# FFN weights turned as pairs of int8 and unpacked by ScalarE, with the raw weights two blocks later

**Trace summary.** The page is one execution under the profiler, slowest core; times in us unless marked ns, Lnnn a source line. Parts: engine busy times, 40 slices in busy tenths (PEclk is TensorE's granted clock), DMA queues, the critical chain, the costliest instruction groups (busy, mean ns, idle before and its releaser), DMA issues.

```text
span 269.4 us, 5065 instructions; the slowest of 8 cores (266.8 to 269.4 us)
## 1 busy us (share of the span) xinstructions
PE 259.4 (96%) x1880; PEld 204.3 (76%) x1880; DVE 208.4 (77%) x534; ACT 131.9 (49%) x273; POOL 82.7 (31%) x129
## 2 busy tenths in 40 slices
PE   8798989999999999999999999999999999999995
PEld 6798989897787787878787878787878777545444
DVE  4234998999699779869895979698969898632594
ACT  2046456773764547253726363654457356521320
POOL 2025230242514232448334132425242702200250
PEclk9999999999999999999999999999999999999999
DMA  6999999999999999999999999999999998403301
GB/s 100 308 303 331 307 341 344 350 341 331 276 318 284 352 279 345 255 381 288 350 279 359 325 312 374 296 353 276 374 243 384 365 300 162 158 0 99 156 2 39
DMA packets 31047, 74.36 MB, mean 276 GB/s; under 512 B 19747, under 2 KB 20175, under 8 KB 24239
## 3 DMA queue, kind: packets, MB, share of 16 engines
q1 hardware_dynamic: 30727, 73.82, 90.7%
q0 software_dynamic: 144, 0.20, 0.2%
q10 hardware_dynamic: 152, 0.02, 0.0%
HBM read 69.33 MB, written 0.37 MB: 259 GB/s over the span
## 4 chain that ended last, share of the span: by engine, by line
PE 79%; DMA 9%; SPq 4%; DVE 3%; POOL 1%; issue 1%; ACT 1%; DVEq 0%; POOLq 0%; ACTq 0%
PE psG L1013 22%; PE psH L1013 20%; PE psO L1091 18%; DMA wq<-in_w 9%; PE psY L1063 6%; PE psS L1042 3%; PE psT L1054 3%; PE psH L1091 3%; SPq L295 1%; POOL gs L505 1%; PE psY L1178 1%; SPq L328 1%; SPq L325 1%; PE psS L1178 1%; PE psH L1236 1%
## 5 line engine op out<-in xcount | busy, mean ns | idle before, releaser
L1013 PE MATMUL psH<-hT,wq 128*128 128x128 f32 x576 | 67.5, 276 | 2.4 <-DMA wq<-in_w 2.4
L1013 PE MATMUL psG<-hT,wq 128*128 128x128 f32 x576 | 69.0, 278 | 0.0
L1013 PEld LDWEIGHTS psG<-hT,wq 128*128 128x128 f32 x576 | 65.7, 192 | 3.4 <-issue 3.2
L1013 PEld LDWEIGHTS psH<-hT,wq 128*128 128x128 f32 x576 | 65.7, 192 | 2.8 <-DMA wq<-in_w 1.4
L730 DVE SCALAR_TENSOR_TENSOR cv<-psH,cw,cv 128x127 f32<-128x127 f32 (+2 forms) x216 | 56.8, 337 | 2.2 <-ACT cv L518 2.2
L518 ACT ACTIVATE cv<-psH,cb,cw 128x128 f32<-128x128 f32 x72 | 27.1, 456 | 55.3 <-PE psH L1013 55.3
L1091 PE MATMUL psO<-wo,xn 128*128 128x512 f32 x112 | 51.1, 598 | 0.0
L745 DVE TENSOR_TENSOR_SCAN LM<-psS,keep_gt 128x512 f32<-128x512 f32 x32 | 37.2, 1202 | 0.0
L1091 PEld LDWEIGHTS psO<-wo,xn 128*128 128x128 f32 x112 | 20.1, 190 | 19.8 <-issue 14.0
L548 ACT ACTIVATE xn<-xg,ncol 128x128 f32<-128x128 f32 x64 | 20.3, 389 | 26.4 <-DVE xg L769 26.4
L398 POOL TENSOR_TENSOR sq<-sq 128x256 f32<-128x256 f32 x15 | 11.9, 792 | 66.9 <-ACT sq L554 66.9
(11 more groups left out here) (223 smaller groups left out, 253.7 us busy)
## 6 DMA issues: line engine op xcount, KB each, us to landing
wq<-in_w SPq DMA_DIRECT2D x36, 1024.0 KB, 14.4
wo<-out_w SPq DMA_DIRECT2D x16, 1024.0 KB, 13.6
raw<-w_gate_up SPq DMA_DIRECT2D x11, 512.0 KB, 15.8
raw<-w_down SPq DMA_DIRECT2D x4, 704.0 KB, 15.1
gu_s<-ws_dram SPq DMA_DIRECT2D x1, 1408.0 KB, 6.9
cwt<-cond_wt SPq DMA_DIRECT2D x4, 256.0 KB, 8.5
c2wt<-cond_wt SPq DMA_DIRECT2D x1, 1024.0 KB, 5.6
guT<-q_raw SPq DMA_TRANSPOSE x22, 14.1
```

Of the source, the lines that this page charges most:

```text
L1013: last = M(ps[:, t * P:(t + 1) * P], wq[i % W_SLOTS][:, k, t * P:(t + 1) * P], hT[:, k, :], start=k == 0, stop=k == KT - 1)
```

**Timings so far.**

| what | before |
|---|---|
| time, median of 3 runs (lowest to highest) | 271.57 us (271.15 to 272.73) |
| span of the profiled execution, slowest core | 269.4 us |
| TensorE busy | 259.4 us (96%) |
| VectorE busy | 208.4 us (77%) |
| ScalarE busy | 131.9 us (49%) |
| GpSimd busy | 82.7 us (31%) |
| DMA packets | 31047, of them 19747 under 512 B |
| bytes moved | 74.36 MB, mean 276 GB/s |
| DMA turns | 22 of `guT` (14.1 us to landing), 4 of `wdT` (9.8 us) |

**Task.**

```python
x = x + attn(cond(x))              # attn: in-projection, conv of 4 taps, Mamba-2 scan, gate, grouped norm, out-projection
x = x + ffn(cond2(x))

# ffn, with weights Wg, Wu [1376, 512] and Wd [512, 1376]
def _quant_w(W):
    ws = jnp.max(jnp.abs(W), axis=1, keepdims=True) / QMAX      # QMAX = 127
    ws = jnp.maximum(ws, 1e-08)
    Wq = jnp.clip(jnp.round(W / ws), -QMAX, QMAX)
    return (Wq, ws)
q, s = _quant_act(x)
gate = jnp.einsum('td,id->ti', q, Wgq) * s * wsg.T
up = jnp.einsum('td,id->ti', q, Wuq) * s * wsu.T
h = jax.nn.silu(gate) * up
q2, s2 = _quant_act(h)
out = jnp.einsum('ti,di->td', q2, Wdq) * s2 * wsd.T
```

**Modification.** The quantised weights are written as int8, two columns beside each other, so that a DMA turn of 2-byte elements moves pairs. One turn handles a whole unit. ScalarE then unpacks the pairs into bf16 `guT` and `wdT`. GpSimd writes the interleaved int8, and clears the second byte of the odd last down tile once. Raw unit u is loaded in block u of SyncE's loop (before: u - 2, with unit 0 among the first weights), reduced by VectorE in block u (before: u - 2), turned in block u + 4 and unpacked in block u + 4; the last four are unpacked in block 15 (three) and after the copy of `wsT` (one). The loads of `dcol` and `ncol` are moved behind `wq` 5.

```diff
             def turn_raw(u):
                 sy.wait_ge(raw_kept, u + 1)
-                if u < N_GU:
-                    for i in range(GU_UNIT):
-                        n = GU_UNIT * u + i
-                        sy.dma_start_transpose(guT[:, :, n * P:(n + 1) * P], q_raw[u % TURN_SLOTS][:, i * DM:(i + 1) * DM]
-                                               ).then_inc(turned[u % TURN_SLOTS], 16)
-                else:
-                    sy.dma_start_transpose(wdT[:, :, (u - N_GU) * P:(u - N_GU + 1) * P], q_raw[u % TURN_SLOTS][:]
-                                           ).then_inc(turned[u % TURN_SLOTS], 16)
+                need(sy, unpacked, u - TURN_SLOTS + 1)
+                pairs = GU_UNIT * DM // PAIR if u < N_GU else TURNED
+                sy.dma_start_transpose(pair_t[u % TURN_SLOTS][:, 0:pairs, :], q_raw[u % TURN_SLOTS][:, 0:pairs * P]
+                                       ).then_inc(turned[u % TURN_SLOTS], 16)
...
-                if i == 3:
-                    load_raw(0)
-                if i == 4:
-                    sy.dma_start(dcol[:], d_col).then_inc(par_loaded, 16)
-                    sy.dma_start(ncol[:], norm_col).then_inc(par_loaded, 16)
+            sy.dma_start(dcol[:], d_col).then_inc(par_loaded, 16)
+            sy.dma_start(ncol[:], norm_col).then_inc(par_loaded, 16)
             load_w(6)
             load_w(7)
-            load_raw(1)
             load_w(8)
             load_wo(0)
             for q in range(NQ):
-                if q < N_UNITS - 2:
-                    load_raw(q + 2)
-                if q >= 2:
-                    turn_raw(q - 2)
+                if q < N_UNITS:
+                    load_raw(q)
+                if q >= 4:
+                    turn_raw(q - 4)
...
-            turn_raw(N_UNITS - 1)
+            turn_raw(NQ - 4)
             sy.dma_start(rms_s[:], spread_of(rms_w).to_broadcast([P, DM])).then_inc(adapter_loaded, 16)
+            turn_raw(NQ - 3)
             sy.wait_ge(proj_done, NBC + 2 * NQ)
             sy.dma_start(c2wt[:, :, RL:], cond2_wt).then_inc(adapter_loaded, 16)
+            turn_raw(NQ - 2)
...
+            def unpack(u):
+                act.wait_ge(turned[u % TURN_SLOTS], 16 * (u // TURN_SLOTS + 1))
+                pairs = pair_t[u % TURN_SLOTS][:].rearrange("p t r -> p (t r)").bitcast(I8).rearrange(
+                    "p (t r j) -> p t j r", t=TURNED, j=2)
+                if u < N_GU:
+                    for i in range(GU_UNIT):
+                        n = GU_UNIT * u + i
+                        last = A(guT[:, :, n * P:(n + 1) * P].rearrange("p (t j) r -> p t j r", j=2),
+                                 pairs[:, KT // 2 * i:KT // 2 * (i + 1), :, :], ACT.Copy)
+                else:
+                    cols = slice((u - N_GU) * P, (u - N_GU + 1) * P)
+                    A(wdT[:, 0:2 * DOWN_PAIRS, cols].rearrange("p (t j) r -> p t j r", j=2), pairs[:, 0:DOWN_PAIRS, :, :], ACT.Copy)
+                    last = A(wdT[:, 2 * DOWN_PAIRS, cols], pairs[:, DOWN_PAIRS, 0, :], ACT.Copy)
+                last.then_inc(unpacked, 1)
...
             for q in range(NQ):
+                if q >= 4:
+                    unpack(q - 4)
+                if q == NQ - 1:
+                    unpack(NQ - 4)
+                    unpack(NQ - 3)
...
             A(wsT[:], psS[0][0:GU + KT, 0:P], ACT.Copy).then_inc(wsT_kept, 1)
+            unpack(NQ - 2)
...
-                if c == 2:
-                    for u in range(PRE_UNITS):
-                        raw_scales(u)
...
-                if q == 0:
-                    raw_scales(PRE_UNITS)
...
-                if q + 1 < NQ and unit_of(q + 1) is not None:
+                if unit_of(q + 1) is not None:
                     raw_scales(unit_of(q + 1))
```

More of the change, by code:

```diff
@@ L19 @@
 I32 = mybir.dt.int32
+I8 = mybir.dt.int8
+I16 = mybir.dt.int16
 U32 = mybir.dt.uint32
@@ L54 @@
 PICK = 16
-PRE_UNITS = 1
+PAIR = 2 * P
+DOWN_PAIRS = FF // PAIR
+TURNED = DOWN_PAIRS + 1
 N_LATE = 2
@@ L91, in sb @@
         def sb(name, shape, dt, over=None):
-            size = 2 if dt == BF16 else 4
+            size = 2 if dt in (BF16, I16) else 4
             for n in shape[1:]:
@@ L176, in build @@
         acc = sb("acc", [P, DM], F32)
-        q_raw = [sb(f"q_raw{i}", [P, FP], BF16) for i in range(TURN_SLOTS)]
+        q_raw = [sb(f"q_raw{i}", [P, TURNED * P], I16) for i in range(TURN_SLOTS)]
+        pair_t = [sb(f"pair_t{i}", [P, TURNED, P], I16) for i in range(TURN_SLOTS)]
         fmax = sb("fmax", [P, GU_UNIT], F32)
@@ L254, in build @@
         turned = [sem(f"turned{i}") for i in range(TURN_SLOTS)]
+        q_zero, unpacked = sem("q_zero"), sem("unpacked")
         wsT_ready, wsT_kept = sem("wsT_ready"), sem("wsT_kept")
@@ L273, in unit_of @@
         def unit_of(q):
[L275 to L283, removed]
+            return q - 1 if 0 <= q - 1 < N_UNITS else None
         block = ctx.enter_context(nc.Block())
@@ L393, in _ @@
             nc.gpsimd.memset(r_col[:, 1:2], -0.5).then_inc(consts, 1)
+            for i in range(TURN_SLOTS):
+                nc.gpsimd.memset(q_raw[i][:, DOWN_PAIRS * P:], 0).then_inc(q_zero, 1)
             def squares(q):
@@ L457, in keep_raw @@
                 pool.wait_ge(raw_round, u + 1)
-                need(pool, turned[u % TURN_SLOTS], turns_before(u))
-                n = GU_UNIT * DM if u < N_GU else FP
-                nc.gpsimd.tensor_scalar(q_raw[u % TURN_SLOTS][:, 0:n], raw[u % RAW_SLOTS][:, 0:n], 1.0, -ROUND, ALU.mult, ALU.add).then_inc(raw_kept, 1)
+                need(pool, turned[u % TURN_SLOTS], 16 * (u // TURN_SLOTS))
+                data, to = raw[u % RAW_SLOTS], q_raw[u % TURN_SLOTS][:].bitcast(I8)
+                n = GU_UNIT * DM if u < N_GU else DOWN_PAIRS * PAIR
+                last = nc.gpsimd.tensor_scalar(to[:, 0:n].rearrange("p (t r j) -> p t j r", r=P, j=2),
+                                               data[:, 0:n].rearrange("p (t j r) -> p t j r", r=P, j=2), 1.0, -ROUND, ALU.mult, ALU.add)
+                if u >= N_GU:
+                    pool.wait_ge(q_zero, TURN_SLOTS)
+                    last = nc.gpsimd.tensor_scalar(to[:, n:].rearrange("p (c j) -> p c j", j=2)[:, :, 0], data[:, n:], 1.0, -ROUND,
+                                                   ALU.mult, ALU.add)
+                last.then_inc(raw_kept, 1)
             def select_lora():
@@ L474, in select_lora @@
                     GP.tensor_tensor(lat_sel[:], lat_sel[:], lat_one[:], ALU.add).then_inc(lora_steps, 1)
-            for u in range(PRE_UNITS):
-                round_raw(u)
-                keep_raw(u)
             for q in range(NQ):
@@ L1198, in _ @@
             low_rank(1)
-            for i in range(TURN_SLOTS):
-                pe.wait_ge(turned[i], 16 * sum(turns_of(v) for v in range(i, N_UNITS, TURN_SLOTS)))
+            pe.wait_ge(unpacked, N_GU)
             keep_clock(psH[0], WARM_NORM)
@@ L1230, in _ @@
                 last.then_inc(q2t_ready, 1)
+            pe.wait_ge(unpacked, N_UNITS)
             for half in range(2):
```

**Predicted.** TensorE, busy throughout 62 to 230 us, was taken to set the time there, so only the edges count: 271.57 - 1.1 (start) + 2.2 (reduction) + 0.9 (last unpack) = 273.6 us, likeliest 273.4, range 271.0 to 275.8 us.

**Outcome.** Slower: a run takes 1.2% more time than it did.

| what | before | after |
|---|---|---|
| time, median | 271.36 us (4 runs) | 274.70 us (3 runs: 273.66, 274.70, 276.12) |
| ratio to before | | 1.0123, 95% interval 1.0068 to 1.0179 |
| span of the profiled execution, slowest core | 269.4 us (core 2) | 272.9 us (core 4) |
| TensorE / VectorE busy | 259.4 / 208.4 us | 261.3 / 212.9 us |
| ScalarE / GpSimd busy | 131.9 / 82.7 us | 148.6 / 86.4 us |

The kernel became slower by 1.2%.

A forecast was written before the change was run, and what follows sets the result against it.

The forecast's parts named there:

- The middle gives nothing: From 62 to 230 us TensorE is always busy, so cheaper turns and fewer small packets gain nothing there.
- The reduction in block 14, together with its forerunner in block 13: VectorE reduces the last raw unit before X of block 15, 1.9 us; the unit before adds 0.3; together +2.2 us.
- The last unpack: On ScalarE between the copies of wsT and x1t: 1.5 us, of which 0.64 is free, so +0.9 us.
- The three unpacks on ScalarE ahead of the scaling of block 15: Near the end, three down units of 1.5 us, 4.5 us in all, just fit before TensorE wants the scaling.
- The start: Moving a 512 KB raw unit and two small loads behind a projection weight removes TensorE's 1.12 us wait: -1.1 us.
- The two surprises it named: Both early TensorE waits gone and VectorE's reduction hidden: about 269.9 us; or a late turn holding ScalarE: some 276 us.

**Why the prediction was right, and where it missed.**

**The main cause.** The change moved work of the FFN weights two blocks later, and so the last of it out of the blocks in which TensorE is not kept waiting, into the last two, where it is. VectorE's reduction of the last raw unit, 1.61 us and two small steps, came to stand ahead of the step that makes X, which TensorE needs for the scan product of block 15. TensorE's wait there grew to 1.82 us: from the scan product of block 14 to that of block 15 it took 6.13 us instead of 4.03, in all 8 cores. ScalarE's last unpack, ahead of a copy that the adapter needs, added 0.60 us. With the last reduction and the last four unpacks put where nobody waits behind them, all else of the change kept, the kernel took 0.9978 of the time before (0.9953 to 1.0002); with them in place it took 1.0123.

**"The middle gives nothing"**, since TensorE is never idle there, was right for the slowest core: it was busy for 168.00 of 168 us before (62 to 230 us) and for 163.00 of 163 after (62 to 225 us), though the whole kernel has 8,500 fewer DMA packets and 16.7 us more work on ScalarE. It was nearly right for the others. From the first gate projection to the scan product of block 14 the cores took 185.24 to 186.08 us before (mean 185.60) and 185.3 in all after. TensorE did wait a little for weights before, 0.46 us near 56 us in one core and 0.25 us near 106 us in another. So the prediction put at nothing what was 0.3 us in the mean; that the change took it away isn't shown. The Trainium skill states, in "DMA: Bandwidth & Descriptors", section "DMA Transpose (X-bar)", that a DMA transpose takes 2-byte elements only. The trace agrees as far as it goes: the int8 values travel as pairs, and the unpacking costs ScalarE two passes of 615 ns for a unit of gate and up.

**The reduction in block 14, together with its forerunner in block 13: +2.2 us** was right; it measured 2.10 us. The estimate of 1.9 us for the reduction with its small steps came out at 1.89: with this reduction alone put behind X, the distance of the two scan products fell from 6.13 to 4.24 us. The 0.3 us of the unit before it is then at most 0.2 (4.24 against 4.03 us); no run moved that unit alone.

**The last unpack: +0.9 us** was the right mechanism in the wrong size: 0.60 us, all of which came back when this unpack alone was put behind the copy of x1t. The prediction put the unit at 1.5 us, of which 0.64 would be free. Neighbouring operations of ScalarE overlap at their ends by about 0.1 us, so that units follow each other every 1.36 us, and the copy of x1t began 1.53 us after the start of that of wsT, against 0.91 us before.

**The three unpacks on ScalarE ahead of the scaling of block 15 "just fit"** was right in the changed kernel, and only because TensorE was late already. When the reduction alone was moved away, TensorE waited 1.14 us for the scaled tiles behind the unpacks, and only 0.5 us was gained of 1.9: from the scan product of block 14 to the end it took 42.9 us, against 43.4 changed and 40.6 before. The prediction gave the reduction its price and the unpacks none; that adds up, but it hides that either of the two alone would delay TensorE. They are two waits of which the longer counts.

**The start: -1.1 us**, by moving a raw unit and two small loads behind a projection's weight, was the step that failed. The prediction took the 1.12 us wait before the sixth projection, seen in the slowest core of one execution, for a property of the order of loads. Over the 8 cores of that execution only that core waited so long. The wait was gone after the change, but with the old order of loads put back into the changed kernel none of 8 cores had it either. The stretch that holds it, from the fourth projection to the first gate projection, took 13.23 us in the mean before, 12.69 in every core after and 12.71 in the mean with the old order put back. So something shortened it by 0.5 us in the mean and 1.4 us in the slowest core, and it wasn't this order. Whether another part of the change or the difference between two executions did it stays open, as the kernel before has one profiled execution.

In the slowest core more than this was lost before the fourth projection. It waited 2.12 us for the second projection's weight, and then ran at the lower clock (32 products in 5.47 us instead of 3.84), so its first gate projection began at 44.09 us against 43.43 in the slowest core before; in the mean of the cores it was 41.42 against 41.76. That long wait comes with the old order too (1.85 and 2.36 us in two cores), so the change isn't shown to cause it.

**The two surprises it named** didn't come. Towards a faster kernel both early waits, 2.4 us, had to go and the reduction had to hide behind other waits: only the wait of 1.12 us went, and the reduction cost its full time. A late turn that holds ScalarE and so TensorE was not seen in the changed kernel: ScalarE waited up to 3.2 us for a turn, and TensorE waited nowhere behind it. With the int8 pairs in the places of the kernel before it was seen: in one core ScalarE waited 6.01 us, and TensorE 1.73 us behind it.

**What the prediction did not have** is the clock. The time rose by 3.3 us, from 271.36 to 274.70, where some 2 us were forecast. The sum without the start's gain would have been 271.57 + 2.2 + 0.9 = 274.7 us, the very median, but part of that agreement is luck, since 2.8 us is the sum of the shown delays. The rest goes with slower starts and lower clocks of single cores: the slowest cores of two of the three executions had a mean clock of 0.993 and 0.988. Its weight in the time was not resolved: with TensorE's wait for X filled with products, so that no clock fell there, the ratio was 1.0094 (1.0061 to 1.0127), which overlaps 1.0123.

**What to carry to other kernels.**

When work off the path is moved later, look at where its last piece ends up. A slot that is free in every steady block may be occupied in the last one, where no further block covers it; here 2 us of VectorE in it cost 2 us. Price such pieces engine by engine, but don't add or dismiss them one by one: with one taken away, the next in the same chain can take its place, as the unpacks here took back 1.38 of the 1.9 us that moving the reduction had gained. A wait read in the slowest core of one execution is not yet a gain: look at all cores first, and put the order back alone to see whether the wait returns.

**What the runs showed of the hardware.**

After TensorE had stood still for 1.8 us behind full load, its granted clock fell to 0.50 in some cores and not in others, though the program and the wait were the same. In the changed kernel core 0 did so, in the wait for X of block 15. Its busy time by stretch, and its timeline, are:

```profile
core 0: us, PE busy (x) PEld busy (x) DVE busy (x) ACT busy (x) POOL busy (x), PEclk, DMA share, GB/s
...
230.00:232.00 2.00, 0.18 (x3) 0.03 (x2) 1.85 (x4) 1.98 (x5) 0.67 (x1) 1.00 0.99 371
232.00:234.00 2.00, 2.00 (x18) 1.31 (x19) 0.88 (x4) 1.99 (x3) 1.92 (x3) 0.78 0.39 144
234.00:236.00 2.00, 2.00 (x4) 0.94 (x3) 1.97 (x4) 2.00 (x5) 1.92 (x3) 0.50 0.00 0
236.00:238.00 2.00, 2.00 (x5) 0.78 (x4) 0.13 (x1) 2.00 (x5) 0.05 (x1) 0.87 0.41 94
```

```profile
231.97 1.09 PE L1079 MATMUL psY<-LM,X 128*64 128x128 f32 x16 [1.82 <-DVE X L778]
233.00 3.68 PE L1107 MATMUL psO<-wo,xn 128*128 128x512 f32 x4
```

The clock is 1.00 while the engine idles (230 to 232 us) and for the scan product after it, which takes its usual 1.09 us; then four products take 3.68 us where they take 1.98 at the full clock (2.4 GHz; 0.50 is 1.2 GHz). Each such fall costs 1.7 us. It was seen in 9 of the 24 profiled cores with this wait (1 of 8 in the changed kernel, 5 of 8 with only the last unpack moved away, 3 of 8 with the loads at the start in their old order) and in none of 32 without it (8 each of the kernel before, with eight products put into the wait, with the reduction moved, which left a wait of 1.14 us, and with both the reduction and the unpacks moved). At the start the same was seen in the changed kernel: the 32 products behind a wait of 2.12 us took 5.47 us in core 4, the slowest, and those behind a wait of 2.25 us took 3.84 us, as at the full clock, in core 3.

```profile
21.96 5.47 PE L1029 MATMUL psH<-hT,wq 128*128 128x128 f32 x32 [2.12 <-DMA wq<-in_w]
```

```profile
22.17 3.84 PE L1029 MATMUL psH<-hT,wq 128*128 128x128 f32 x32 [2.25 <-DMA wq<-in_w]
```

The Trainium skill, in "TensorE: Matmul & The Clock Gate", section "Part 1: The HAM clock gate (the "warmup" mystery)", says that the clock is set to one of two values by how busy the array has been recently. The rows above agree with their 1.00 and 0.50 (values between are means over a fall), and so does the filled wait, in which the clock stayed up. With eight cores the chance that one is hit is higher than for one, and the slowest sets the time.
